# A token group moved ahead of layer 2's first half, and the norms' one-element steps written with per-partition scalars

## The edit

The token group's matmuls go from behind the second half of layer 2 to ahead of its first half, in the tile in which they already were. In `normalise` the third, fourth and fifth one-element step become `tensor_scalar` with one tensor operand and the others as per-partition scalars; they were two `scalar_tensor_tensor` and a `tensor_tensor`. What is computed stays the same.

```diff
@@ TensorE, tile
+                group = group_of(g, j)
+                if group is not None:
+                    token_group(group)
                 if second:
                     layer2(i - 1, 0, (z_hi, z_lo))
-                group = group_of(g, j)
                 if not w2_turns:
                     slot(3)
                 if second:
                     layer2(i - 1, 1, (z_hi, z_lo))
-                if group is not None:
-                    token_group(group)
@@ VectorE, normalise
-                dve.scalar_tensor_tensor(out=w[:, 2:3], in0=w[:, 1:2], scalar=w[:, 1:2], in1=w[:, 0:1],
-                                         op0=ALU.mult, op1=ALU.mult).then_inc(s, 1)
+                dve.tensor_scalar(w[:, 2:3], w[:, 1:2], w[:, 1:2], w[:, 0:1], ALU.mult, ALU.mult).then_inc(s, 1)
                 dve.wait_ge(s, base + 3)
-                dve.scalar_tensor_tensor(out=w[:, 3:4], in0=w[:, 2:3], scalar=1.5, in1=w[:, 1:2],
-                                         op0=ALU.add, op1=ALU.mult).then_inc(s, 1)
+                dve.tensor_scalar(w[:, 3:4], w[:, 2:3], 1.5, w[:, 1:2], ALU.add, ALU.mult).then_inc(s, 1)
                 dve.wait_ge(s, base + 4)
                 if l == 0:
-                    dve.tensor_tensor(w[:, 4:5], w[:, 3:4], scale_col, ALU.mult).then_inc(s, 1)
+                    dve.tensor_scalar(w[:, 4:5], w[:, 3:4], scale_col, None, ALU.mult).then_inc(s, 1)
                 else:
-                    dve.tensor_tensor(w[:, 4:5], w[:, 3:4], row_mean[1][:, 0:1], ALU.mult).then_inc(s, 1)
+                    dve.tensor_scalar(w[:, 4:5], w[:, 3:4], row_mean[1][:, 0:1], None, ALU.mult).then_inc(s, 1)
```

## What the kernel has to compute

```python
h = tok_kernel(log_dt, x, B, inv_A_real, A_imag, 1024)        # 8 x 128 rows: 2*Re(sum of C*exp(dtA*l))
h = concatenate([h, text(codebook, x_txt)], axis=1)           # 8 x 512 rows: trigrams, decaying sum in time
h = h + layernorm(h) @ (weight * block_mask).T                # layer 1, 1024 x 1024
h = h + layernorm(h) @ (dequant(base_packed, scales) + w_ortho).T   # layer 2, 1024 x 1024
# out: (8, 640, 1024) float32
```

## The kernel as it stood

| what | value |
|---|---|
| median of 3 runs | 1062.53 us (1060.89 to 1065.08) |
| profiled execution: its time, its span | 1064.93 us, 1063.1 us |
| TensorE matmuls (PE), busy | 958.6 us, 90% |
| VectorE (DVE), busy | 705.6 us, 66% |
| ScalarE (ACT), busy | 457.3 us, 43% |
| GpSimd (POOL), busy | 375.4 us, 35% |
| granted TensorE clock, mean | 0.974 |

### One profiled run, no edit

The page is one execution under the profiler, slowest core; times in us unless marked ns, Lnnn a source line. Parts: engine busy times, 40 slices in busy tenths (PEclk is TensorE's granted clock), DMA queues, the critical chain, the costliest instruction groups (busy, mean ns, idle before and its releaser), DMA issues.

```text
span 1063.1 us, 14744 instructions
## 1 busy us (share of the span) xinstructions
PE 958.6 (90%) x4658; PEld 467.8 (44%) x4658; DVE 705.6 (66%) x1549; ACT 457.3 (43%) x780; POOL 375.4 (35%) x492
## 2 busy tenths in 40 slices
PE   3285589989998999999999989999999999999998
PEld 2152344534453454445444534544454544444443
DVE  6978978686767657775867686577658544344332
ACT  3783453433534444344335344433443354445321
POOL 2899589390066008302900560083029000000000
PEclk9997599999999999999999999999999999999999
DMA  8740222322232232342222222323423222522422
GB/s 247 264 144 1 39 61 64 65 60 65 60 65 59 64 85 51 68 102 64 59 64 59 64 59 64 79 52 69 104 61 60 60 60 60 119 60 60 98 62 60
DMA packets 184548, 81.39 MB, mean 77 GB/s; under 512 B 171840, under 2 KB 175040, under 8 KB 184512
## 3 DMA queue, kind: packets, MB, share of 16 engines
q1 hardware_dynamic: 184512, 80.94, 32.1%
HBM read 18.00 MB, written 20.97 MB: 37 GB/s over the span
## 4 chain that ended last, share of the span: by engine, by line
PE 44%; DVE 29%; ACT 11%; issue 10%; DMA 3%; SPq 2%; DVEq 1%; ACTq 0%
PE psB L418 8%; PE psB L419 8%; PE psB L420 8%; PE psA L403 5%; PE psA L404 5%; PE psA L402 5%; DVE s L819 4%; ACT z L610 4%; DVE hrow L967 3%; DVE prod L811 3%; DVE ln L929 3%; PE psT L437 3%; DVE prod L807 3%; ACT z L686 2%; DMA h_rows_lo<-s_lo 2%
## 5 line engine op out<-in xcount | busy, mean ns | idle before, releaser
L402 PE MATMUL psA<-w_hi,s_hi 128*128 128x512 f16 x640 | 246.2, 385 | 3.7 <-DVE w_lo L789 3.7
L404 PE MATMUL psA<-w_hi,s_lo 128*128 128x512 f16 x640 | 245.9, 384 | 0.0
L403 PE MATMUL psA<-w_lo,s_hi 128*128 128x512 f16 x640 | 245.8, 384 | 0.0
L418 PE MATMUL psB<-w_hi,z_hi 128*128 128x512 f16 x624 | 237.5, 381 | 3.8 <-DVE w_lo L789 3.8
L420 PE MATMUL psB<-w_hi,z_lo 128*128 128x512 f16 x624 | 237.5, 381 | 0.0
L419 PE MATMUL psB<-w_lo,z_hi 128*128 128x512 f16 x624 | 237.5, 381 | 0.0
L580 ACT ACTIVATE s_hi<-s 128x256 f16<-128x256 f32 x160 | 66.4, 415 | 261.4 <-DVE s L819 259.7
L610 ACT ACTIVATE z<-hrow,row_mean 128x1024 f32<-128x1024 f32 x80 | 91.9, 1148 | 138.7 <-DVE row_mean L948 71.8
L1286 POOL TENSOR_TENSOR zg<-zp,ones 128x80 f32<-128x80 f32 x16 | 5.7, 358 | 386.2 <-PE psT L437 386.1
L955 DVE SCALAR_TENSOR_TENSOR hrow<-psB,ws,hrow 128x512 f32<-128x512 f32 x80 | 59.7, 746 | 59.0 <-PE psB L420 58.8
L404 PEld LDWEIGHTS psA<-w_hi,s_lo 128*128 128x128 f16 x640 | 63.3, 99 | 77.8 <-issue 4.1
(11 more groups left out here) (207 smaller groups left out, 1355.9 us busy)
## 6 DMA issues: line engine op xcount, KB each, us to landing
out<-hrow SPq DMA_DIRECT2D x39, 512.0 KB, 2.9
tok<-in_L_attn_weight SPq DMA_DIRECT2D x8, 512.0 KB, 6.9
tok<-in_L_ffn_w_ortho SPq DMA_DIRECT2D x6, 512.0 KB, 4.3
w_hi<-in_L_ffn_base_packed SPq DMA_DIRECT2D x1, 2048.0 KB, 10.3
s<-in_L_attn_mask SPq DMA_DIRECT2D x3, 512.0 KB, 8.1
z_parts<-in_L_attn_mask SPq DMA_DIRECT2D x3, 512.0 KB, 6.3
idx<-in_x_txt SPq DMA_DIRECT2D x8, 129.0 KB, 3.4
idx<-in_x_txt SPq DMA_DIRECT2D x8, 128.0 KB, 3.5
```

The source lines that it names most:

```text
L402: pe.matmul(psA[:, h, :], hi, wh, start=(k == 0), stop=False)
L403: pe.matmul(psA[:, h, :], hi, wl, start=False, stop=False)
L404: mm = pe.matmul(psA[:, h, :], lo, wh, start=False, stop=(k == KT - 1))
L418: pe.matmul(psB[:, h, :], z_cols[0][:, k, :], wh, start=(k == 0), stop=False)
```

## Timing with the edit

New time over old: 0.9728, so faster.

The kernel with the change took 1034.24 us (median of 4, 1032.88 to 1035.23) beside 1061.71 us before (median of 4): a ratio of 0.9728, 95% interval 0.9703 to 0.9753. The 27.5 us are more than the forecast of 1046 us allowed (1039 to 1056).

The account below looks back on a forecast made before the run. From about 300 us TensorE sets the pace, waiting 21.2 us in all for VectorE's product. Of a 2.50 us wait 2.3 + 0.2 goes in each of seven batches, 17 us: 1062.5 - 17 gives 1046 us, range 1039 to 1056.

Parts of the forecast that it names:

- That the new forms would not stretch: Norm's one-element steps: new forms behave like the step with one tensor and immediates, never over 155 ns in 80 calls.
- The price of the forms, 2.3 us per batch: Chain from norm to the product TensorE awaits: shorter by (1.55 - 0.22) + (1.12 - 0.16), about 2.3 us.
- That the earlier eviction is worth little, a few tenths of a microsecond per batch: Ahead of layer 2: most of VectorE's 6.04 us wait for the maximum goes, but only a few tenths are gain.
- That GpSimd's earlier start would come to nothing net: GpSimd's next group: starts some 10 us sooner and meets other VectorE work, put at nothing net.
- That a batch loses some 3 us: TensorE's waits for VectorE's trigram product: 21.2 us over seven batches, some 3 us each, 2.50 us at first tile's end.
- the lower bound of 1039 us: Whole kernel: the fast end of the forecast range, 1039 to 1056 us, around 1046 us.
- The sum: Whole kernel: 2.3 + 0.2 us saved in each of seven batches, 17 us; 1062.5 - 17 gives 1046 us.

Follow-up runs that it names:

- the order alone: Against the kernel before: token group moved ahead of layer 2, norm steps kept in their old forms; 1048.33 us beside 1064.38, ratio 0.9851.

## Looking back

### Why the prediction was right in direction and too small

**The main cause.** Two things make the cost: GpSimd's long instructions hold up VectorE's instructions that read two tensors from SBUF, and in the text batches TensorE waits for VectorE. With GpSimd's products cut to one column (which leaves out most of the token rows' powers) and the work of the other engines as it was, the kernel before took 1018.93 us beside 1064.38, a batch of four tiles fell from 97.7 to 91.7 us, and TensorE had no wait left in it. The change, 27.5 us in all, takes 3.7 of these 6.0 us per batch in two ways: it takes the norm's one-element steps out of the contest, and it moves GpSimd's burst. On the hold-up the Trainium skill says in "SBUF — State Buffer", section "SBUF: two separate sides": the port pair that the two engines share is an exclusive lock, and a VectorE op with two SBUF inputs and a GpSimd op that reads SBUF block each other for the whole instruction. The trace agrees for VectorE's side: a step of 0.22 us took 1.55 us and ended at 514.76, where the running GpSimd product ended at 514.75. It agrees for GpSimd's side too: a product of 128x64 that took 0.32 us at 520.05 took 1.35 us at 518.62, over a VectorE instruction with two tensors (`z_parts`, 1.23 us) that had started at 518.57.

**That the new forms would not stretch: right.** In 80 calls the third step took 272 to 274 ns, where it had taken 219 to 1810. The Trainium skill says in "SBUF — State Buffer", section "Who interferes with whom", that a VectorE instruction with at most one SBUF input, outside the two-port modes, does not contend with GpSimd. With per-partition scalars for the other operands the steps here behave so.

**The price of the forms, 2.3 us per batch: right for a batch, too small for the kernel.** With the forms alone a batch took 95.6 us in place of 97.7: 2.1 us. The prediction had put the two stretched steps back to 0.22 and 0.16 us; the new forms take 0.27 and 0.21. The kernel took 1041.45 us in place of 1064.38, so the forms alone gave 23 us where seven batches of 2.3 make 16. Of the difference 3.7 us were won ahead of the first token group, which the prediction did not count.

**That the earlier eviction is worth little, a few tenths of a microsecond per batch: right that it is little, and nothing of it could be measured.** With the token group moved and GpSimd's burst held back to the border of the tiles, VectorE's wait for the eviction fell from 40.6 us (seven waits) to 9.0 us (six), and the time stayed (ratio 1.001, 0.9996 to 1.0025); 0.2 us in each of seven batches, a ratio of 0.9987, would lie outside this interval.

**That GpSimd's earlier start would come to nothing net: wrong, and this is the step that failed most.** The token group's move lets GpSimd start 10 us sooner, and the prediction put that at nothing without a row that says so. By itself the move gave 16 us (1048.33 beside 1064.38), and all of it went when only GpSimd's start was put back. What the earlier start changes is read from the timeline and not shown by a run: the first 5 us of a burst now lie under VectorE's wait of 4.80 us for layer 2, and products of over 1 us behind them meet the maximum of the token rows (one tensor, 1.22 us as before), where before such products met the second norm of the next tile. With the move alone the longest third step from 300 to 760 us was 0.98 us in place of 1.81. That the start of the burst carries the gain is shown.

**That a batch loses some 3 us: wrong, it lost 6.0.** The 21.2 us of waits were spread over seven batches, and the batch read closely had waits of 2.50 and 0.51 us. In that batch TensorE had also run for 3.4 us at half its clock. The batch ahead of it had waits of 2.01, 1.56 and 0.50 us, the second behind another pair of stretched steps (1.80 us at 431.30 and 0.89 us at 433.33), and the prediction's sum has no term for that pair. It ran at full clock, had 97.71 - 93.15 = 4.56 us without a matmul, and took the same 97.7 us. The prediction let TensorE set the pace; in the stretch of the slower matmuls, which cost nothing, VectorE did. The second wait and the pair ahead of it, in the timeline of before:

```profile
431.30 1.80 DVE L929 SCALAR_TENSOR_TENSOR ln<-ln 128x1 f32<-128x1 f32 x1
...
433.33 0.89 DVE L936 TENSOR_TENSOR ln<-ln,rowcoef 128x1 f32<-128x1 f32 x1
...
435.49 0.28 PE L389 MATMUL psG<-hot,cb 128*128 128x256 f16 x1 [1.56 <-DVE prod L807]
```

The length of a batch against its work, 91.7 us, has the whole loss; a list of waits has only those that it names. So the 23.5 us that the lower bound of 1039 us allowed, some 2 us more than all the waits on the list, were too few.

**The sum.** Forecast: 2.5 us in each of seven batches, 17 us. Measured: 97.7 to 94.0, 3.7 us per batch, and 25.1 us from the first token group to the last (638.2 to 613.1), most of the 27.5 us. The forms alone gave 23 us and the move alone 16 us, and together less than their sum, as each takes away some of the same waits of TensorE.

### What to carry to other kernels

Where GpSimd works beside VectorE, look at the longest call and not the median of VectorE's small instructions: a one-element step with two SBUF tensors took up to 2.2 us here, in place of 0.16, because it lasted until a GpSimd instruction ended. On a chain that others wait for, write such a step with one tensor and per-partition scalars (here 0.05 us more per step where GpSimd is quiet), and treat the start of a GpSimd burst as something to place: 10 us sooner was worth 16 us here. Size what a wait costs by the length of a whole period against its work at full clock, in a period without a drop of the clock.

### What was not expected of the hardware

TensorE's granted clock fell to half (0.51 from 521.3 to 524.7 us, that is to 1.2 GHz of 2.4) behind a wait of 2.50 us, and the batch took no longer for it: 97.76 us beside 97.71. TensorE had been waiting for VectorE, and the slower matmuls took the place of a wait: the batch ahead, without a drop, had a wait of 1.56 us 13 us behind its first one, and this batch has none there. Where VectorE set the pace, as here, the drop cost nothing.

It cost something where TensorE was nearer to setting the pace. With the order alone, two batches with waits of 2.0 us took 94.89 us at full clock and 95.81 us with a drop behind the wait (granted clock 0.98 over the batch). After the change no such drop is left from the first token group on: the granted clock is 1.00 in every batch of the profiled execution.

The contest is not for the norm's small steps only: with GpSimd's products narrowed VectorE's busy time per batch fell from 68.8 to 61.3 us, and the change took only 1.7 of these 7.5 us (67.12 us after). The 94.0 - 91.7 = 2.3 us per batch that are left are then likely owed to larger two-tensor instructions. From 300 to 760 us those that are longer in the mean after the change than with the narrowed products are the scan `s<-decay,s,prod` (989 beside 757 ns), `s_lo<-s,s_hi` (534 beside 423) and `hrow<-h_rows_lo,rowscale,hrow` (1446 beside 1264); what each of them costs is not shown.
